# One level of Strassen's scheme in the two 1024x1024 layers of a float32 decoder layer

## The edit

Two chunks now go together. Each 1024x1024 layer over two chunks of 512 tokens is seen as a 2x2 block product (input halves by output halves, and two chunks) and computed with one level of Strassen's scheme in Winograd's form: seven products of 512x512 by 512 tokens instead of eight. VectorE makes the sums of activation blocks T1 to T4, which are split in high and low parts like the plain ones; two PSUM groups of four banks gather the products, with copies by ScalarE (the seed, U2, P5) and additions by VectorE (C22, U4) between them. GpSimd makes the four sums of weight blocks for each layer and stores them in HBM; the weight blocks and sums are then streamed into three 1 MB buffers, one for each of the 28 products, plain ones by GpSimd's queue and sums by SyncE's. The hidden weights are not resident any more. The first layer's sums are made during the attention stage, the second layer's after it. The looks at the weights now lie in the last three layer passes, two for each product, and the transposed activations are also kept in HBM for the general branch.

```diff
+HALF = FK // 2
+SUPERS = CHUNKS // 2
+LAYERS = 2 * SUPERS
+STEPS = 7
+B11, T2, B21, T1, T3, B22, T4 = range(STEPS)
+C11_OUT, C22_OUT, C12_OUT, C21_OUT = range(2 * STEPS, 2 * STEPS + 4)
+OPERANDS = 2 * STEPS + 4
+ON_X = (True, True, False, False, True, False, True)
+FRESH = (True, False, False, True, False, False, False)
+PLAIN = {0: (0, 0), 2: (1, 0), 6: (1, 1)}
+SUMS = {1: 0, 4: 1, 5: 2, 3: 3}
+C11, C22, C12, C21 = 0, HALF, 2 * HALF, 3 * HALF
+Z_SLOTS = 4
+A_SLOTS = 3
+X_BANKS = [[4, 5, 6, 7], [2, 3, 0, 1], [2, 3, 6, 7], [0, 1, 4, 5]]
+Y_BANKS = [[2, 3, 0, 1], [4, 5, 6, 7], [0, 1, 4, 5], [2, 3, 6, 7]]
...
+def load_sums(layer, p):
+    g = STEPS * layer + p
+    if g >= A_SLOTS:
+        sp.wait_ge(prod_done, HALF * (g - A_SLOTS + 1))
+    if g < STEPS:
+        for i in range(2):
+            sp.wait_ge(prep_stored[i], 16 * HALF // 2)
+    elif g < 2 * STEPS:
+        sp.wait_ge(prep_stored[2], 16 * HALF)
+    sp.dma_start(a_blk[g % A_SLOTS][:, :, :].bitcast(F32),
+                 sums_d[layer % 2, :, SUMS[p], :, :]).then_inc(got_sums[g % A_SLOTS], 16)
...
+for g in range(STEPS, LAYERS * STEPS):
+    layer, p = divmod(g, STEPS)
+    if p in SUMS:
+        load_sums(layer, p)
+    for i in range(LOOKS_A_STEP):
+        if LOOKS_A_STEP * (g - STEPS) + i < LOOKS:
+            load_look(next(looks))
...
+def load_prep(j):
+    layer, k = divmod(j, HALF)
+    if layer:
+        into, i = prep_late, 2
+        if k:
+            pool.wait_ge(prep_stored[2], 16 * k)
+    else:
+        into, i = prep[k % 2], k % 2
+        if k >= 2:
+            pool.wait_ge(prep_stored[i], 16)
+    for half in range(2):
+        c = HIDDEN[layer] + (HALF * half + k) * F
+        nc.gpsimd.dma_start(into[:, 2 * half:2 * half + 2, :].rearrange("p a o -> p (a o)"),
+                            ffn_w[:, c:c + F]).then_inc(got_prep[i], 16)
+def sums(j):
+    layer, k = divmod(j, HALF)
+    b, i = (prep_late, 2) if layer else (prep[k % 2], k % 2)
+    a11, a21, a12, a22 = range(4)
+    def combine(to, x, y, op):
+        nc.gpsimd.tensor_tensor(b[:, to, :], b[:, x, :].bitcast(F32), b[:, y, :].bitcast(F32), op).then_inc(prep_step, 1)
+    pool.wait_ge(got_prep[i], 32 * (k + 1 if layer else k // 2 + 1))
+    combine(a22, a21, a22, ALU.add)
+    pool.wait_ge(prep_step, 4 * j + 1)
+    combine(a21, a11, a21, ALU.subtract)
+    pool.wait_ge(prep_step, 4 * j + 2)
+    combine(a11, a22, a11, ALU.subtract)
+    pool.wait_ge(prep_step, 4 * j + 3)
+    combine(a12, a12, a11, ALU.subtract)
+    pool.wait_ge(prep_step, 4 * j + 4)
+    nc.gpsimd.dma_start(sums_d[layer, :, :, k, :], b[:, :, :].bitcast(F32)).then_inc(prep_stored[i], 16)
+def load_plain(layer, p):
+    g = STEPS * layer + p
+    if g >= A_SLOTS:
+        pool.wait_ge(prod_done, HALF * (g - A_SLOTS + 1))
+    elif g < 2:
+        pool.wait_ge(prep_stored[g], 32)
+    i_half, o_half = PLAIN[p]
+    blocks = ffn_w[:, HIDDEN[layer % 2]:HIDDEN[layer % 2] + FK * F].rearrange("p (k o) -> p k o", o=F)
+    nc.gpsimd.dma_start(a_blk[g % A_SLOTS][:, :, :],
+                        blocks[:, i_half * HALF:(i_half + 1) * HALF, o_half * T:(o_half + 1) * T]
+                        ).then_inc(got_plain[g % A_SLOTS], 16)
 pool.wait_ge(got_wout[1], 16)
+load_prep(0)
+load_prep(1)
+nc.gpsimd.dma_start(W[:, :], ffn_w[:, W1:H1]).then_inc(got_W, 16)
+sums(0)
 pool.wait_ge(got_bout, 16)
 add_bias(0)
 factors(0, 0, 0)
+load_prep(2)
+sums(1)
+add_bias(1)
+factors(0, 1, 2)
+factors(1, 0, 4)
+load_prep(3)
+sums(2)
+add_bias(2)
+factors(0, 2, 6)
+factors(1, 1, 8)
+sums(3)
+load_plain(0, 2)
+add_bias(3)
+factors(0, 3, 10)
+factors(1, 2, 12)
+load_plain(0, 0)
+nc.gpsimd.dma_start(W_out[:, :], ffn_w[:, W3:WCOLS]).then_inc(got_W_out, 16)
+pool.wait_ge(x2T_kept[0], 16)
+pool.wait_ge(x2T_kept[1], 16)
+pool.wait_ge(xs_ready, 2)
+load_prep(4)
+factors(1, 3, 14)
...
+for j in range(HALF, 2 * HALF):
+    sums(j)
+    if j + 1 < 2 * HALF:
+        load_prep(j + 1)
+for layer, p in ((0, 6), (1, 0), (1, 2), (1, 6), (2, 0), (2, 2)):
+    load_plain(layer, p)
...
+def gates(s):
+    for i in range(GATE_SLOTS):
+        tile = i % FK
...
+        act.wait_ge(gate_done, GATE_SLOTS * s + i + 1)
+        nc.scalar.activation(raw[:, i % HALF, :], ps[:, GATE_PAIRS[s][i % 3], :], ACT.Silu,
+                             scale=scales[:, tile:tile + 1]).then_inc(silu_made, 1)
+        if 1 <= i <= HALF:
+            gated_hi(s, B11, R11, i - 1, i - 1)
+        if HALF < i <= 2 * HALF:
+            gated_hi(s, B21, R21, i - 1 - HALF, i - 1)
+        if i >= 14:
+            summed_hi(2 * s, T2, RT2, i - 14)
+        if s == 0:
+            if i == 1:
+                second_norm(CHUNKS - 2)
+            if i == 4:
+                keep_x2T(1)
+                split_x_hi(1)
...
+def hidden(layer):
+    s, l = divmod(layer, 2)
+    X, Y = X_BANKS[layer], Y_BANKS[layer]
+    op = STEPS * l
+    def gelu(block, m, to, source):
+        tile = FK * (2 + l) + m + (HALF if block in (C21, C22) else 0)
+        nc.scalar.activation(to[:, m, :], source, ACT.Gelu, scale=scales[:, tile:tile + 1]).then_inc(gelu_made, 1)
+    def gelu_bank(block, m, p, bank, to, freed_by):
+        if m == 0:
+            wait_z_ready(act, s, op + freed_by)
+        act.wait_ge(prod_done, steps_done(layer, p, m))
+        gelu(block, m, to, ps[:, bank, :])
+    if l:
+        for k in range(HALF):
+            gelu_hi(layer - 1, C21, s, op + B21, R21, k)
+    for m in range(HALF):
+        act.wait_ge(prod_done, steps_done(layer, 0, m))
+        if l:
+            act.wait_ge(gelu_made, 4 * HALF * (layer - 1) + C21 + m + 1)
+        elif m == 0:
+            act.wait_ge(gate_made, GATE_SLOTS * (s + 1))
+        nc.scalar.copy(ps[:, Y[m], :], ps[:, X[m], :]).then_inc(seeded, 1)
+    for k in range(HALF):
+        summed_hi(layer, T1, R11, k)
+    for m in range(HALF):
+        act.wait_ge(prod_done, steps_done(layer, 1, m))
+        if layer:
+            act.wait_ge(u4_made, HALF * (layer - 1) + m + 1)
+        nc.scalar.copy(U2[:, m, :], ps[:, X[m], :]).then_inc(u2_made, 1)
+    if layer == 1:
+        split_x_hi(2)
+    for k in range(HALF):
+        summed_hi(layer, T3, R12, k)
+    if layer == 0:
+        second_norm(CHUNKS - 1)
+    for m in range(HALF):
+        gelu_bank(C11, m, 2, Y[m], R11, T1)
+    for k in range(HALF):
+        if l:
+            gelu_hi(layer - 1, C22, s, op + B22, R22, k)
+        else:
+            gated_hi(s, op + B22, R22, k, 3 * HALF + k)
+    for m in range(HALF):
+        if m == 0:
+            wait_z_ready(act, s, op + B22)
+        act.wait_ge(prod_done, steps_done(layer, 3, m))
+        nc.scalar.copy(R22[:, m, :], ps[:, Y[m], :]).then_inc(p5_copied, 1)
+    for k in range(HALF):
+        summed_hi(layer, T4, R21, k)
+    for k in range(HALF):
+        gelu_hi(layer, C11, s, C11_OUT if l else STEPS + B11, R11, k)
+    for m in range(HALF):
+        act.wait_ge(c22_made, HALF * layer + m + 1)
+        gelu(C22, m, R22, R22[:, m, :])
+    for m in range(HALF):
+        gelu_bank(C12, m, 5, Y[m], R12, T3)
+    if l:
+        for k in range(HALF):
+            gelu_hi(layer, C22, s, C22_OUT, R22, k)
+        for k in range(HALF):
+            gelu_hi(layer, C12, s, C12_OUT, R12, k)
+    else:
+        for k in range(HALF):
+            summed_hi(layer + 1, T2, RT2, k)
+    for m in range(HALF):
+        gelu_bank(C21, m, 6, X[m], R21, T4)
+    if l:
+        for k in range(HALF):
+            gelu_hi(layer, C21, s, C21_OUT, R21, k)
...
+def sum_T1(layer, k):
+    s, l = divmod(layer, 2)
+    wait_z_ready(dve, s, STEPS * l + B11, k + 1)
+    nc.vector.tensor_tensor(R11[:, k, :], R12[:, k, :], R11[:, k, :], ALU.subtract).then_inc(t_made[T1], 1)
+def sum_T2(layer, k):
+    dve.wait_ge(t_made[T1], HALF * layer + k + 1)
+    if layer and k == 0:
+        dve.wait_ge(t_made[T4], HALF * layer)
+    nc.vector.tensor_tensor(RT2[:, k, :], R22[:, k, :], R11[:, k, :], ALU.subtract).then_inc(t_made[T2], 1)
+def sum_T3(layer, k):
+    nc.vector.tensor_tensor(R12[:, k, :], R22[:, k, :], R12[:, k, :], ALU.subtract).then_inc(t_made[T3], 1)
+def sum_T4(layer, k):
+    s, l = divmod(layer, 2)
+    wait_z_ready(dve, s, STEPS * l + B21, k + 1)
+    dve.wait_ge(t_made[T2], HALF * layer + k + 1)
+    nc.vector.tensor_tensor(R21[:, k, :], R21[:, k, :], RT2[:, k, :], ALU.subtract).then_inc(t_made[T4], 1)
...
+def hidden(layer):
+    s, l = divmod(layer, 2)
+    X, Y = X_BANKS[layer], Y_BANKS[layer]
+    op = STEPS * l
+    def look_some(p):
+        for _ in range(LOOKS_A_STEP):
+            if layer and LOOKS_A_STEP * (STEPS * (layer - 1) + p) + _ < LOOKS:
+                look(next(looks))
+    def c22_and_u4(m):
+        dve.wait_ge(p5_copied, HALF * layer + m + 1)
+        dve.wait_ge(prod_done, steps_done(layer, 4, m))
+        nc.vector.tensor_tensor(R22[:, m, :], ps[:, X[m], :], R22[:, m, :], ALU.add).then_inc(c22_made, 1)
+        nc.vector.tensor_tensor(ps[:, Y[m], :], ps[:, Y[m], :], U2[:, m, :], ALU.add).then_inc(u4_made, 1)
+    if l:
```

(325 more changed lines are left out.)

379 lines of the change are left out of this document (165 added, 214 removed).

## What the kernel has to compute

```python
def _tlin(x, w, s):
    return jnp.einsum('bsi,oi->bso', x, w) * s
h = jax.nn.silu(_tlin(x, w1_w, w1_s)) * _tlin(x, w2_w, w2_s)   # 256 -> 1024, twice
h = jax.nn.gelu(_tlin(h, h1_w, h1_s), approximate=False)       # 1024 -> 1024
h = jax.nn.gelu(_tlin(h, h2_w, h2_s), approximate=False)       # 1024 -> 1024
return _tlin(h, w3_w, w3_s)                                    # 1024 -> 256
...
x = _layernorm(x + _L0_attn_ref(x, L0_attn_Wq, L0_attn_Wk, L0_attn_Wv, L0_attn_Wo), axis=-1)
x = _layernorm(x + _L0_xattn_ref(x, ctx_1024, ...), axis=-1)
x = _layernorm(x + _L0_ffn_ref(x, ...), axis=-1)
```

## Baseline

| | us |
|---|---|
| median of 3 runs | 412.77 (411.81 to 415.28) |
| profiled execution | 413.89, span 412.2 |
| TensorE matmul busy | 389.4 (94%) |
| VectorE busy | 199.4 (48%) |
| ScalarE busy | 167.1 (41%) |
| GpSimd busy | 38.7 (9%) |
| granted TensorE clock, mean | 0.985 |
| DMA moved | 34.00 MB |

### One profiled run, no edit

The page is one execution under the profiler, slowest core; times in us unless marked ns, Lnnn a source line. Parts: engine busy times, 40 slices in busy tenths (PEclk is TensorE's granted clock), DMA queues, the critical chain, the costliest instruction groups (busy, mean ns, idle before and its releaser), DMA issues.

```text
span 412.2 us, 4849 instructions
## 1 busy us (share of the span) xinstructions
PE 389.4 (94%) x1902; PEld 323.8 (79%) x1902; DVE 199.4 (48%) x438; ACT 167.1 (41%) x292; POOL 38.7 (9%) x65
## 2 busy tenths in 40 slices
PE   8998987797999999999999999999999999999991
PEld 4785877585888889878888898788888888888891
DVE  4235686682524424858353349672524473321234
ACT  2132577566635233652242426424334263332420
POOL 1104256202200000001000000010000000100002
PEclk9998999998999999999999999999999999999997
DMA  7997545100121121221312112213121000100001
GB/s 255 431 425 262 217 150 208 35 0 2 36 70 37 35 70 37 69 73 35 97 61 65 40 37 70 72 35 121 37 70 37 0 2 0 52 2 0 0 2 55
DMA packets 9979, 34.00 MB, mean 82 GB/s; under 512 B 1440, under 2 KB 2144, under 8 KB 9184
## 3 DMA queue, kind: packets, MB, share of 16 engines
q1 hardware_dynamic: 8016, 20.52, 15.5%
q0 software_dynamic: 864, 11.53, 7.1%
q10 hardware_dynamic: 1072, 1.59, 1.1%
HBM read 31.54 MB, written 2.10 MB: 82 GB/s over the span
## 4 chain that ended last, share of the span: by engine, by line
PE 74%; DMA 9%; DVE 7%; POOL 4%; ACT 3%; issue 1%; SPq 0%; POOLq 0%; DVEq 0%
PE ps L983 52%; PE ps L961 8%; PE ps L1005 7%; DMA w_orig<-in_ffn_w 4%; DMA xT<-in_x_feat 3%; DMA wout<-in_wout 2%; PE ps L920 2%; DVE w_orig L587 2%; POOL rstd L346 1%; PE ps L822 1%; POOL ub L355 1%; ACT x_all L426 1%; DVE stats L593 1%; DVE w_int L585 1%; ACT res L419 1%
## 5 line engine op out<-in xcount | busy, mean ns | idle before, releaser
L983 PE MATMUL ps<-h_hi,W 128*128 128x512 f32 x512 | 200.5, 392 | 0.7 <-DVE h_lo L698 0.7
L983 PE MATMUL ps<-h_lo,W 128*128 128x512 f32 x512 | 199.8, 390 | 0.0
L698 DVE TENSOR_TENSOR h_lo<-hf,h_hi 128x512 fp32r<-128x512 f32 x96 | 63.2, 686 | 135.0 <-ACT h_hi L488 134.8
L983 PEld LDWEIGHTS ps<-h_hi,W 128*128 128x128 f32 x512 | 96.5, 189 | 21.7 <-DVE h_lo L698 1.6
L983 PEld LDWEIGHTS ps<-h_lo,W 128*128 128x128 f32 x512 | 96.5, 189 | 20.0
L517 ACT ACTIVATE hf<-ps,scales 128x512 f32<-128x512 f32 x64 | 40.5, 686 | 142.2 <-PE ps L983 142.2
L488 ACT CAST h_hi<-hf 128x512 fp32r<-128x512 f32 x96 | 56.1, 621 | 6.3 <-DVE hf L722 6.3
L961 PE MATMUL ps<-xs_hi,W 128*128 128x512 f32 x128 | 50.4, 394 | 2.9 <-DVE res L652 2.9
L961 PE MATMUL ps<-xs_lo,W 128*128 128x512 f32 x128 | 49.9, 390 | 0.0
L496 ACT ACTIVATE hf<-ps,scales 128x512 f32<-128x512 f32 x32 | 22.0, 689 | 37.6 <-PE ps L961 37.5
L341 POOL TENSOR_TENSOR rstd<-mv,eps 128x4 f32<-128x4 f32 (+2 forms) x14 | 4.2, 297 | 316.8 <-DVE mv L598 316.8
(11 more groups left out here) (91 smaller groups left out, 273.3 us busy)
## 6 DMA issues: line engine op xcount, KB each, us to landing
w_orig<-in_ffn_w SPq DMA_DIRECT2D x32, 352.0 KB, 2.9
W<-in_ffn_w POOLq DMA_DIRECT2D x5, 2048.0 KB, 9.0
xT<-in_x_feat SPq DMA_DIRECT2D x3, 512.0 KB, 6.5
xt<-in_x_tok SPq DMA_DIRECT2D x3, 512.0 KB, 4.2
layer_out<-fin SPq DMA_DIRECT2D x3, 512.0 KB, 4.3
wv<-in_wv SPq DMA_DIRECT2D x2, 512.0 KB, 7.1
wout<-in_wout SPq DMA_DIRECT2D x2, 512.0 KB, 8.9
ctx_chunk<-in_ctx_feat SPq DMA_DIRECT2D x2, 512.0 KB, 6.3
```

The lines of the kernel that those rows point to most:

```text
L698: nc.vector.tensor_tensor(h[1][:, tile % FK, :], hf[tile % HF][:, :], h[0][:, tile % FK, :].bitcast(F32), ALU.subtract).then_inc(h_ready, 1)
L983: mm = nc.tensor.matmul(bank(slot, b), W[:, c:c + P], h[part][:, k, :], start=(k == 0 and part == 0), stop=(k == FK - 1 and part == 1))
```

## Measured

Slower: a run takes 9.1% more time than it did.

The changed kernel takes 450.22 us (448.26 to 451.21) against 412.75 us: the ratio is 1.091, interval 1.084 to 1.097. The profiled execution has a span of 449.5 us and a mean granted clock of 0.924.

A forecast was written before the change was run, and what follows sets the result against it. TensorE was taken to bound the kernel where the change acts: 412.8 - 29 = 384 us, plus 5 (VectorE), 9 (norms and gates) and 12 (second set) gives 410, less a few us of overlap: 407 us, range 390 to 423.

The forecast's parts named there:

- the saving: Hidden layers on TensorE: 896 matmuls instead of 1024, at 0.228 us each, worth 29 us.
- the size of the wait for GpSimd's second set: First hidden layer pass, seventh product: plain block lands at about 62 us, wanted at 44; stall up to 18, taken as 12.
- The prediction's own worst case: GpSimd blocks slower beside busy VectorE, stores 7 us each: second set stalls TensorE by 28 us, kernel ends at 422 us.
- VectorE's load: Second layer of the first pair: VectorE's 56 us of work against 51 us of TensorE, counted as 5 us.
- the gates: Attention stage and before the gates: GpSimd's additions delay a norm that ScalarE awaits, 9 us of TensorE idle.
- the overlap that was taken off: Whole kernel: waits overlap, as VectorE catches up while TensorE stalls; a few us off, from 410 to 407 us.

## Afterwards

### Why the prediction was wrong

The prediction was 407 us, a gain; the kernel takes 450.2 us. **The main cause is the making of the second layer's weight sums on GpSimd, one serial chain with a single buffer, which holds back the request for the plain block of the first layer pass's seventh product: TensorE waits 36 us for it. With the second set left out (the second layer then reads the first layer's sums) the changed kernel took 411.0 us instead of 450.2 us; with only its sixteen additions left out, its loads and stores kept, the wait was 13.8 us and the time 428.3 us.**

- *Right, the saving.* 128 matmuls at 0.228 us were to save 29 us. With both faults below removed (no second set of sums, blocks of sums requested earlier; 392.5 us) the two layers took 104.9 us in the first pair of chunks and 104.25 us in the second, 209 us in all, against 1024 x 0.228 = 233.5 us before: 24 us. Of the missing 5 us, 4 are that one matmul now takes 0.233 us (896 x 0.0045); what slows them was not tried.
- *The step that failed: the size of the wait for GpSimd's second set.* The prediction had the mechanism and the place, but its term was 12 us where 36 us were measured. It put the chain at 9 us to its start, 4 blocks of additions (21 us), 3 rounds of a store and a load (9 us each) and 5 us for the plain block, 62 us in all against a need at 44 us. The trace has 8.7 us to the start, 23.2 us of additions, rounds of 18.3, 10.1 and 10.3 us from the last addition to the next, and 10.7 us from the last addition to the plain block's landing: 81 us against 45 us. So the rounds (12 us more) and the plain block (6 us more) were mis-sized most, the additions by 2 us. In the rounds a store or load of 1 MB, taken as half of a 2 MB load (4.5 us), took 4.3 to 4.7 us in the later ones, with over a microsecond of issue and gaps a round that had no term, and 8.55 us each in the first one. The remaining 6 us of the miss are that the sum of 18 us was cut to 12 us on the hope that something would come earlier, and nothing did. The prediction's own worst case, slow additions and stores of 7 us, put this wait at 28 us and the time at 422 us: right in kind, but 8 us short of this wait and without the fault of SyncE's queue below.
- *Why the first round was slow is argued, not tested.* While it ran, SyncE's queue requested two 1 MB blocks of sums (at 123.2 and 130.6 us) and a 512 KB copy (131.0 us), and nothing more until 184 us. With the additions left out three transfers fell into the like stretch and took 6.6, 6.4 and 9.8 us, the later ones 4.3 to 4.7 us. The Trainium skill ("Trainium Kernel Development and Optimization", Key Constraints) says that DMAs issued from SyncE, ScalarE and GpSimd all run on the same 16 DMA engines and interleave. By that rule the slow first round is shared transfer time; both traces agree in that the same transfers took 45 to 70% of that time once SyncE's were through. The plain block took 9.7 us at the end; the chain's last store, the next product's plain block and SyncE's next loads were under way with it, which was not tried apart either.
- *Missed: SyncE's queue.* The prediction had no term for it. In the last three layer passes blocks of sums were requested in order behind look loads (two for each product, four where a plain block's product stands between), which wait for VectorE to finish older looks; three times, each behind four look loads, TensorE waited 3.5 to 4.7 us for the block, 12.2 us in all. With the sums requested ahead of the looks the kernel took 431.3 us, 19 us less. The 7 us beyond the waits are, as far as the trace shows, the clock: after each wait TensorE worked 5 to 6 us at 1.2 GHz, some 2.5 us more than its matmuls take at the full clock.
- *Wrong, VectorE's load.* 5 us were set aside because VectorE's 56 us of work in one layer pass exceed TensorE's 51 us. With both faults out, TensorE waited for VectorE once in the hidden layers, 0.3 us; VectorE was busy 84% of the time in the second pair and 45.7 of 52.2 us in the pass that the prediction had in mind. Its low parts back to back start 0.60 us apart (four of them in 2.5 us), not the 0.69 us that the mean of single spans gave, so its load was below TensorE's, though not by much.
- *Too much, the gates.* 9 us were added for the norms that wait behind GpSimd's first set. TensorE's waits before and in the gates of the first pair add up to 7.3 us (3.6 + 2.5 + 1.2), but the kernel before already had 5.8 us at the like places (2.9 ahead of its first gates, 2.9 for the next norm), and with both faults removed the changed kernel had 5.8 us too. So the change added 1.5 us at most.
- *Missed, small.* From TensorE's last matmul to the end the kernel now takes 11.5 us (438.0 to 449.5) instead of 8.3 us (403.9 to 412.2).

The balance: 413.5 us before, -24 us in the two layers and +3 us at the end give the 392.5 us measured with both faults removed; +19 us for SyncE's queue and +39 us for the second set give 450 us. Of the 43 us between forecast and measured time, 24 us are the size of the wait for the second set and 19 us SyncE's queue; that the rest comes to nothing is luck, since too much at the gates and for VectorE covers the smaller saving, the longer end, the overlap that was taken off and the half clock behind the long wait.

### What to carry to other kernels

When a change moves a resident operand to one that is prepared and streamed, write down the preparation as a serial chain with every store, load and issue in it and compare its end with the moment of need; here 81 us stood against 45 us, and the smaller product count could not pay for it. Look at what stands ahead of each new request in the queue that issues it: a request behind one that waits for a slow engine inherits that wait, and one line moved took 19 us off here. Look at the granted clock behind each wait of TensorE of a few us; where it was at the half level here, it cost another 2 to 3 us.

### What the runs showed of the hardware

- In the changed kernel the half clock came with each of TensorE's four waits for a weight block, the shortest 3.5 us (0.50 from 224.3 us on, during a wait of 4.7 us), and outlasted them by 4 to 6 us of uninterrupted matmuls. It does not follow from the length of a wait alone: a wait of 3.6 us ahead of the gates was followed by matmuls at a granted clock of 1.00, and the same wait in the kernel without the second set by matmuls at 0.50. The Trainium skill ("TensorE: Matmul & The Clock Gate", Part 1) gives 1.2 GHz after idleness and 2.4 GHz once the engine is busy again; the traces agree, with a matmul of 512 columns every 0.43 us behind the wait and every 0.23 us otherwise.
- A GpSimd addition of 128x512 took 1.26 to 1.64 us, mean 1.39 us, about 2.7 ns for a column. The four blocks of four took 6.4 and 5.8 us beside a VectorE that was busy throughout, then 5.8 us with VectorE idle for most of the time and 5.3 us with it idle: some slowing beside a busy VectorE at most, far too little for the 36 us. The Trainium skill ("GPSIMD Engine Reference", section 3.1) has about 2.6 cycles an element for the two-input addition; an estimate by that page is 512 x 2.6 / 1.2 GHz = 1.1 us, below what the trace shows.
- With both faults removed VectorE was busy 84% of the time in the hidden layers of the second pair, 47.9 of 52.1 us in the first of its two layer passes, and TensorE did not wait for it there.
